# Two graph layers over a 10000 x 10000 matrix: row sums of four column chunks from a second, row-wise load of the matrix, summed by ScalarE; layer two done early for eight chunks instead of ten

## The chip, the cores and the metric

The kernel runs on one core of a Trainium2 chip. The core has TensorE (PE in the profile), VectorE (DVE), ScalarE (ACT), GpSimd (POOL) and SyncE (SP), which work from separate instruction queues and wait for each other by semaphores. The metric is device time in microseconds (us); lower is better. The kernel before takes 2259.56 us (median of three runs, 2259.2 to 2260.81).

## What is computed

```python
def L0(user, item, adj, W_item, b_item, W_user, b_user):
    h = item @ W_item.T + b_item
    b = user @ W_user.T + b_user
    return relu(adj @ h + b)

def L1(x, adj, W, b):
    rowsum = adj.sum(axis=1)
    d = rowsum ** -0.5            # 0 where rowsum is 0
    return ((d[:, None] * adj * d[None, :]) @ x) @ W.T + b

h = maximum(layernorm(x), 0);  x = x + L0(h, item_feat, adj, ...)
h = maximum(layernorm(x), 0);  x = x + L1(h, adj, W, b)
```

`adj` is 10000 x 10000 in float32 (400 MB), every feature matrix 10000 x 128. Layer one needs `adj` times the item features and the row sums of `adj` (the bias `b_item` is scaled by them); layer two needs `adj` times the normalised, scaled result of layer one, with the same row sums in the scale. So `adj` is read at least once whole and once more for the part of layer two that isn't known yet on the first reading.

## The kernel before

**Blocks and chunks.** The rows of `adj` are cut into 20 blocks `b` of 512 (the last has 272), the columns into 20 chunks `k` of 512 (the last holds only 272 that count, and is called the tail chunk). One step is one chunk of one block, stored transposed: a tile `raw` of 128 partitions by 2048 elements (four planes of 128 columns of `adj` by 512 rows), 1 MB. Pass one takes all 20 chunks of every block. Pass two takes, for block `b`, the chunks from `min(b, EARLY)` on.

**Early chunks.** Layer two's features of chunk `k` are finished in pass one during block `k + 1`. A step of pass one with `k < min(b, EARLY)` multiplies its chunk by both feature sets, one into `s_ps` (layer one), one into `part_ps` (the early part of layer two), and pass two then skips it. `EARLY` is 10. The features of early chunks live in SBUF slots of their own (`H2_LO`, `H2_HI`, two slots of 2 KB per partition for each chunk), those of the others are written to memory and loaded again into slots of the item features in pass two.

**Three kinds of step.** In a *native* step (N) PE multiplies `raw` in float32 as it is: four matmuls, which the trace shows as eight instructions of L704. In a *split* step (S) ACT copies `raw` to `a_hi` in a shorter format (L352), DVE subtracts to get `a_lo` (L524), and PE makes three products of four tiles each, twelve matmuls (L712, L714 on `a_hi`, L721 on `a_lo`). A *double* step (D) is a split one whose chunk is an early one: 24 matmuls, one split. `is_native` with `NATIVE_UNTIL` and `STAY_NATIVE` says which chunks of which blocks are native, 69 in pass one and 3 in pass two.

**Row sums.** In every step of pass one DVE adds three planes of `raw` to `acc` (L553) and POOL the fourth to `acc_plane` (L317). At a block's end DVE folds the four (L558 to L562), PE turns the fold into row sums (L736), and DVE copies these to `sums_sb` (L615) at position 3 of the next block.

**Order.** The order of the steps in a block is written out by hand, a string of kinds for each block (`ORDERS`); `order_of` fills in the chunks of each kind in rising order. Every engine walks through all steps in that order. The end work of block `n` (the small products L744 and L746, biases, layer norm) is spread over fixed positions of block `n + 1`: DVE's statistics at positions 10 and 12, ACT's normalisation at position 13 (L392, L399), the load of the next `x` rows at position 8 (L380, on ACT's queue).

**Buffers.** `raw` has five slots, filled by SP (L261); a slot is free when the split, the sum by DVE and the sum by POOL of its chunk are done, or PE is done with a native one. `a_hi` and `a_lo` have two slots each: ACT may split chunk `s` when PE has done with the `a_hi` products of split chunk `s - 2`, and DVE may write `a_lo` when PE has done with all of `s - 2`. Each engine takes its instructions in order, so whatever ACT waits for delays the splits behind it.

## Time and profile before

| | |
|---|---|
| median of three runs | 2259.56 us |
| the profiled execution | 2258.52 us, span of its instructions 2256.7 us |
| PE busy | 2239.2 us (99%), granted clock 0.999 over the span |
| DVE busy | 2102.3 us (93%) |
| ACT busy | 1253.7 us (56%) |
| POOL busy | 553.2 us (25%), in pass one alone |
| moved by DMA | 714.93 MB, mean 317 GB/s |

Pass one ends about 1556 us into the span. The page's strip of 40 slices shows PE at nine tenths or more in all slices but the first, DVE at nine tenths through pass one and eight in pass two. Its row of GB/s stands between 240 and 384 in pass one and around 400 to 413 in pass two. PE's rows overlap a little, since the end of a matmul is modelled; the distance from start to start is what one costs.

### The profile page before, as it was taken

How to read it: one execution, taken by the hardware profiler on the slowest of the kernel's cores; microseconds unless marked ns; L12 is line 12 of the kernel's file. 1: busy time of each engine (PE TensorE's matmuls, PEld its weight loads, DVE VectorE, ACT ScalarE, POOL GpSimd, SP SyncE). 2: the span in 40 equal slices, each digit the busy share in tenths (PEclk: the TensorE clock that was granted, in tenths of full speed). 3: DMA queues.
4: the chain of work that ended last, by engine and by line, in shares of the span. 5: the costliest groups of instructions: out<-in, count | busy, mean ns of one | idle time of the engine just before them, and what ended most of it. 6: DMA issues, size and time to landing. Idle time of an engine off the chain costs nothing.

```text
span 2256.7 us, 26528 instructions
## 1 busy us (share of the span) xinstructions
PE 2239.2 (99%) x9848; PEld 1762.2 (78%) x9848; DVE 2102.3 (93%) x1798; ACT 1253.7 (56%) x1024; POOL 553.2 (25%) x448
## 2 busy tenths in 40 slices
PE   8999999999999999999999999999999999999999
PEld 5666677777778888888888888889788888888887
DVE  7999999999999999999999999998888888888888
ACT  3354444455555455455455455456677676767665
POOL 2443433333323323324324324332000000000000
PEclk9999999999999999999999999999999999999999
DMA  9988877877777767776776776768999999999997
GB/s 384 350 334 312 312 292 303 312 276 275 285 270 264 271 252 256 272 271 241 273 271 240 274 268 244 275 209 332 409 395 402 402 392 400 413 408 411 413 409 300
DMA packets 118208, 714.93 MB, mean 317 GB/s; under 512 B 13120, under 2 KB 14144, under 8 KB 38208
## 3 DMA queue, kind: packets, MB, share of 16 engines
q1 hardware_dynamic: 98928, 679.72, 78.8%
q10 hardware_dynamic: 19152, 33.53, 4.0%
q8 instruction: 77, 1.26, 0.2%
q14 instruction: 51, 0.42, 0.1%
HBM read 695.45 MB, written 17.74 MB: 316 GB/s over the span
## 4 chain that ended last, share of the span: by engine, by line
PE 93%; DVE 3%; ACT 1%; DMA 1%; issue 1%; SPq 0%; ACTq 0%; DVEq 0%
PE s_ps L721 21%; PE s_ps L712 21%; PE s_ps L714 21%; PE s_ps L704 10%; PE part_ps L712 6%; PE part_ps L714 6%; PE part_ps L721 6%; DVE a_lo L524 2%; ACT a_hi L352 1%; DVE acc L553 1%; PE nat L746 1%; PE nat L744 1%; PE nat L766 1%; PE h_ps L736 1%; DMA feat_f<-items 1%
## 5 line engine op out<-in xcount | busy, mean ns | idle before, releaser
L352 ACT ACTIVATE a_hi<-raw 128x2048 fp32r<-128x2048 f32 (+1 forms) x583 | 1091.0, 1877 | 726.9 <-PE s_ps L714 343.5
L524 DVE TENSOR_TENSOR a_lo<-raw,a_hi 128x2048 fp32r<-128x2048 f32 (+3 forms) x583 | 1265.2, 2175 | 124.8 <-ACT a_hi L352 121.5
L712 PE MATMUL s_ps<-a_hi,feat 128*128 128x512 f32 (+1 forms) x2252 | 893.1, 398 | 5.6 <-ACT a_hi L352 5.5
L714 PE MATMUL s_ps<-a_hi,feat 128*128 128x512 f32 (+1 forms) x2252 | 864.2, 385 | 0.0
L317 POOL TENSOR_TENSOR acc_plane<-acc_plane,raw 128x512 f32<-128x512 f32 (+1 forms) x340 | 433.6, 1275 | 974.1 <-DVE a_lo L524 882.4
L553 DVE TENSOR_TENSOR acc<-acc,raw 128x1536 f32<-128x1536 f32 (+1 forms) x360 | 619.6, 1721 | 3.6
L721 PE MATMUL s_ps<-a_lo,feat 128*128 128x512 f32 (+1 forms) x2252 | 602.6, 388 | 5.6 <-DVE a_lo L524 4.7
L712 PEld LDWEIGHTS s_ps<-a_hi,feat 128*128 128x128 f32 x2252 | 423.6, 188 | 101.4 <-issue 17.4
L714 PEld LDWEIGHTS s_ps<-a_hi,feat 128*128 128x128 f32 x2252 | 423.8, 188 | 93.4 <-issue 13.1
L721 PEld LDWEIGHTS s_ps<-a_lo,feat 128*128 128x128 f32 x2252 | 411.9, 188 | 107.1 <-DVE a_lo L524 28.3
L704 PE MATMUL s_ps<-raw,feat_f 128*128 128x512 f32 (+1 forms) x576 | 256.2, 591 | 0.4 <-DMA raw<-adj 0.4
L712 PE MATMUL part_ps<-a_hi,feat 128*128 128x512 f32 (+1 forms) x580 | 220.6, 382 | 0.0
L714 PE MATMUL part_ps<-a_hi,feat 128*128 128x512 f32 (+1 forms) x580 | 220.6, 382 | 0.0
L704 PEld LDWEIGHTS s_ps<-raw,feat_f 128*128 128x128 f32 x576 | 108.8, 190 | 112.5 <-issue 107.4
L721 PE MATMUL part_ps<-a_lo,feat 128*128 128x512 f32 (+1 forms) x580 | 151.0, 382 | 0.0
L712 PEld LDWEIGHTS part_ps<-a_hi,feat 128*128 128x128 f32 x580 | 108.9, 188 | 21.1
L714 PEld LDWEIGHTS part_ps<-a_hi,feat 128*128 128x128 f32 x580 | 108.9, 188 | 21.0
L721 PEld LDWEIGHTS part_ps<-a_lo,feat 128*128 128x128 f32 x580 | 107.0, 188 | 21.0
L329 POOL TENSOR_TENSOR tmp<-tmp,bu_sb 128x128 f32<-128x128 f32 x80 | 96.5, 1228 | 16.6 <-ACT tmp L424 16.6
L383 ACT ACTIVATE root<-rec 128x12 f32<-128x12 f32 (+2 forms) x21 | 4.4, 211 | 93.1 <-DVE rec L594 93.1
L412 ACT ACTIVATE s_t<-s_ps 128x512 f32<-128x512 f32 (+1 forms) x20 | 11.7, 584 | 59.4 <-PE part_ps L721 55.0
L362 ACT ACTIVATE feat<-feat_f 128x512 fp32r<-128x512 f32 x39 | 24.0, 620 | 27.4 <-DMA feat_f<-items 27.4
(69 smaller groups left out, 716.2 us busy)
## 6 DMA issues: line engine op xcount, KB each, us to landing
raw<-adj SPq DMA_DIRECT2D x624, 1024.0 KB, 6.7
raw<-adj_last SPq DMA_DIRECT2D x30, 544.0 KB, 4.6
x_and_d<-x1d ACTq DMA_DIRECT2D x20, 258.0 KB, 5.2
x_in<-x_and_d ACTq DMA_DIRECT2D x20, 258.0 KB, 10.2
feat_f<-items SPq DMA_DIRECT2D x20, 256.0 KB, 9.7
x_in<-xs ACTq DMA_DIRECT2D x20, 256.0 KB, 4.2
out<-res ACTq DMA_DIRECT2D x20, 256.0 KB, 7.5
part_of_second<-res ACTq DMA_DIRECT2D x18, 256.0 KB, 2.0
```

Of the source, the lines that this page charges most:

```text
L317: nc.gpsimd.tensor_tensor(plane, plane, raw[:, st.slot, 3 * n:4 * n], ALU.add).then_inc(plane_summed, 1)
L329: nc.gpsimd.tensor_tensor(tmp[:, c], tmp[:, c], bu_sb[:], ALU.add).then_inc(bias_ready, 1)
L352: nc.scalar.activation(a_hi[:, st.s % SPLIT, 0:st.width], raw[:, st.slot, 0:st.width], ACT.Copy).then_inc(a_hi_ready, 1)
L362: nc.scalar.activation(feat[c.hi][:], feat_f32[c.lo][:], ACT.Copy).then_inc(feat_hi_ready, 1)
L524: nc.vector.tensor_tensor(a_lo[:, st.s % SPLIT, 0:width], raw[:, st.slot, 0:width], a_hi[:, st.s % SPLIT, 0:width].bitcast(f32), ALU.subtr ...
L553: nc.vector.tensor_tensor(here, here, planes_of(st), ALU.add).then_inc(summed, 1)
L704: last = nc.tensor.matmul(out_, feat_f32[lo][:, t], raw[:, st.slot, t * n:t * n + n], start=opens and t == 0, stop=closes and t == C - 1)
L712: nc.tensor.matmul(out_, feat[lo][:, t], high[:, t * n:t * n + n], start=opens and t == 0, stop=False)
L714: last = nc.tensor.matmul(out_, feat[hi][:, t], high[:, t * n:t * n + n], start=False, stop=False)
L721: last = nc.tensor.matmul(out_, feat[hi][:, t], low[:, t * n:t * n + n], start=False, stop=closes and not st.tail and t == C - 1)
L736: last = nc.tensor.matmul(sums_ps[:, c:c + 1], total[:, c * P:(c + 1) * P], ones[:], start=True, stop=True)
L744: nc.tensor.matmul(nat[:, c * F:(c + 1) * F], s_t[:, c * P:(c + 1) * P], wi_sb[:], start=True, stop=False)
```

## The change

`EARLY` goes from 10 to 8. The 8 KB per partition that this frees hold `rows_in`. For blocks 1 to 18 the chunks 12 to 15 (kind Q in the order strings) are no longer summed by DVE and POOL. They are still split and multiplied like any S step. Instead ACT loads the same four chunks of `adj` a second time, by rows (128 rows by 2048 columns, 1 MB, on ACT's DMA queue, four per block), and a copy with an accumulating output gives the row sums of 128 rows at once (`row_sums`). There is one `rows_in` buffer, so a load waits for the sum before it. DVE adds the two parts where it copied before. Five chunks that were native become split (`NATIVE_UNTIL`), and all order strings are new.

```diff
-EARLY = 10
+EARLY = 8
+ROW_SUMMED = (12, 13, 14, 15)
+ROW_AT = {6: 0, 10: 1, 14: 2, 18: 3}
-NATIVE_UNTIL = {9: 10, 8: 8, 7: 7, 6: 7, 5: 6, 4: 5, 3: 3, 2: 3}
+NATIVE_UNTIL = {9: 10, 8: 8, 7: 7, 6: 6, 5: 5, 4: 4, 3: 3, 2: 1}
+def by_rows(b, k):
+    return 1 <= b < NB - 1 and k in ROW_SUMMED
 ORDERS = [
-    "NSNSSSNSNSNSNSNSSNNS",
+    "NSSNSNSSNSNSSNNSNSNS",
...
-    "NSDSSSSDDSDDDDSSDSDD",
-    "NSDSSSSDDSDDDDSSDSDD",
-    "SSSDSSNSDDDDDDDSSDDS",
+    "NSQDSSDDDSDQSDDQSDQS",
+    "NSDQSSSDQDDQQDDDSSDS",
+    "NSSSSSDSSDDSDSDDSDDS",
 ]
...
+            def load_rows_of_adj(i):
+                if i:
+                    act.wait_ge(rows_added, i)
+                act.dma_start(rows_in[:], adj_rows[i // C, i % C]).then_inc(rows_loaded, 16)
+
+            def add_rows(b, c):
+                i = C * (b - 1) + c
+                act.wait_ge(rows_loaded, 16 * (i + 1))
+                if b >= 3:
+                    act.wait_ge(sums_saved, b - 1)
+                nc.scalar.activation(rows_in[:], rows_in[:], ACT.Copy,
+                                     accum_out=row_sums[:, b % 2, c:c + 1]).then_inc(rows_added, 1)
...
+                if 1 <= st.turn < NB - 1 and st.pos in ROW_AT:
+                    add_rows(st.b, ROW_AT[st.pos])
+                if 1 <= st.turn < NB - 1 and st.pos - 1 in ROW_AT and C * (st.b - 1) + ROW_AT[st.pos - 1] + 1 < C * (NB - 2):
+                    load_rows_of_adj(C * (st.b - 1) + ROW_AT[st.pos - 1] + 1)
+                if st.turn == 0 and st.pos == 17:
+                    load_rows_of_adj(0)
...
-                if st.pos == 0:
+                if st.pos == 0 or st.by_rows:
                     return
...
-                    nc.vector.tensor_copy(sums_sb[:], sums_ps[:, 0:C]).then_inc(sums_saved, 1)
+                    if 1 <= n < NB - 1:
+                        dve.wait_ge(rows_added, C * n)
+                        nc.vector.tensor_tensor(sums_sb[:], sums_ps[:, 0:C], row_sums[:, n % 2],
+                                                ALU.add).then_inc(sums_saved, 1)
+                    else:
+                        nc.vector.tensor_copy(sums_sb[:], sums_ps[:, 0:C]).then_inc(sums_saved, 1)
```

On ACT, in block 18 (from the copy of the block before's result to the root of the layer norm), this is the kernel before; `a_hi<-raw` is a split, `x_in<-xs` the load of the next rows of `x`:

```order
L412 ACTIVATE s_t<-s_ps 128x512
L416 ACTIVATE res<-part_ps 128x512
L352 ACTIVATE a_hi<-raw 128x2048
L420 DMA part_of_second<-res 128x512
L352 ACTIVATE a_hi<-raw 128x2048 x3
L424 ACTIVATE tmp<-bi_sb,sums_sb 128x128 x4
L352 ACTIVATE a_hi<-raw 128x2048 x3
L380 DMA x_in<-xs 128x512
L352 ACTIVATE a_hi<-raw 128x2048 x3
L383 ACTIVATE root<-rec 128x12
```

The same stretch after, where `rows_in,row_sums<-rows_in` is a row sum and `rows_in<-adj_rows` the load for the next one:

```order
L365 ACTIVATE a_hi<-raw 128x2048 x3
L451 ACTIVATE tmp<-bi_sb,sums_sb 128x128 x4
L365 ACTIVATE a_hi<-raw 128x2048
L388 ACTIVATE rows_in,row_sums<-rows_in 128x2048
L365 ACTIVATE a_hi<-raw 128x2048
L381 DMA rows_in<-adj_rows 128x2048
L365 ACTIVATE a_hi<-raw 128x2048
L407 DMA x_in<-xs 128x512
L365 ACTIVATE a_hi<-raw 128x2048 x2
L388 ACTIVATE rows_in,row_sums<-rows_in 128x2048
L365 ACTIVATE a_hi<-raw 128x2048
L410 ACTIVATE root<-rec 128x12
```

A row sum stands between two splits at positions 6 and 10, and the load of `x` stands on ACT's queue behind a 1 MB load.

On DVE, at the start of block 19 (272 rows, so a split is 128x1088), before; `a_lo` is the low part, `acc` the column sums, `tmp<-acc,tmp` the end of block 18's fold:

```order
L562 TENSOR_TENSOR tmp<-acc,tmp 128x512
L524 TENSOR_TENSOR a_lo<-raw,a_hi 128x1088 x2
L548 TENSOR_TENSOR acc_plane<-raw 128x272
L550 TENSOR_TENSOR acc<-raw 128x3x272
L524 TENSOR_TENSOR a_lo<-raw,a_hi 128x1088
```

And after:

```order
L595 TENSOR_TENSOR tmp<-acc,tmp 128x512
L557 TENSOR_TENSOR a_lo<-raw,a_hi 128x1088
L581 TENSOR_TENSOR acc_plane<-raw 128x272
L583 TENSOR_TENSOR acc<-raw 128x3x272
L557 TENSOR_TENSOR a_lo<-raw,a_hi 128x1088
```

The block's only native step has moved from position 6 to position 0; behind it DVE's list in block 19 has the same instructions as before, since this block isn't summed by rows.

On ACT, at the very start (`feat<-feat_f_1_50` makes the item features of chunk 1 ready for split steps), before:

```order
L362 ACTIVATE feat<-feat_f_0_49 128x512
L352 ACTIVATE a_hi<-raw 128x2048
L362 ACTIVATE feat<-feat_f_1_50 128x512
L362 ACTIVATE feat<-feat_f_10_59 128x512
L352 ACTIVATE a_hi<-raw 128x2048
```

And after:

```order
L375 ACTIVATE feat<-feat_f_0_49 128x512
L375 ACTIVATE feat<-feat_f_1_50 128x512
L365 ACTIVATE a_hi<-raw 128x2048 x2
L375 ACTIVATE feat<-feat_f_10_59 128x512
```

The features of chunk 1 now come ahead of the first split.

## Rows read from the trace of the kernel before

**Rows 1.** The page, part 1 and the granted clock.

```profile
PE 2239.2 (99%) x9848; PEld 1762.2 (78%) x9848; DVE 2102.3 (93%) x1798; ACT 1253.7 (56%) x1024; POOL 553.2 (25%) x448
...
PEclk9999999999999999999999999999999999999999
```

**Rows 2.** The waits, PE's: engine, line waited for, us in total, times, longest.

```profile
PE s_ps L712 <- ACT a_hi L352: 5.5, 4, 3.5
PE s_ps L721 <- DVE a_lo L524: 4.7, 8, 1.5
```

**Rows 3.** The chain in block 4, in order of time: start us, us, what.

```profile
312.32 3.43 PE s_ps L704 x8
...
320.30 0.91 PE part_ps L721 x4
...
323.93 3.43 PE s_ps L704 x8
```

**Rows 4.** Windows: blocks 0, 1, 11, 19; last row pass two's block 0.

```profile
5.70:79.60 73.90, 65.00 (x203) 38.75 (x204) 66.25 (x62) 31.68 (x29) 25.22 (x18) 0.98 1.00 394
79.60:145.20 65.60, 65.60 (x240) 42.81 (x240) 64.41 (x65) 28.30 (x32) 24.74 (x22) 1.00 0.90 345
...
1084.50:1168.90 84.40, 84.40 (x380) 68.99 (x379) 80.95 (x71) 43.34 (x39) 28.95 (x22) 1.00 0.73 263
1506.50:1555.80 49.30, 48.57 (x381) 47.76 (x379) 46.09 (x70) 27.99 (x39) 16.46 (x22) 1.00 0.74 254
1555.80:1614.80 59.00, 58.84 (x247) 44.44 (x248) 47.15 (x51) 40.49 (x39) 4.84 (x5) 1.00 1.02 407
```

**Rows 5.** Groups by form in block 11.

```profile
L524 DVE TENSOR_TENSOR a_lo<-raw,a_hi 128x2048 fp32r<-128x2048 f32 x19 | 43.7, 2302 | 3.0 <-ACT a_hi L352 3.0
L352 ACT ACTIVATE a_hi<-raw 128x2048 fp32r<-128x2048 f32 x19 | 36.4, 1916 | 27.3 <-PE part_ps L714 11.3 <-PE s_ps L714 10.8 <-DVE x1d L625 4.2
L553 DVE TENSOR_TENSOR acc<-acc,raw 128x1536 f32<-128x1536 f32 x18 | 31.6, 1757 | 0.0
```

**Rows 6.** Timeline of ACT, block 0: start us, us, instruction, idle before.

```profile
11.44 1.91 ACT L352 ACTIVATE a_hi<-raw 128x2048 fp32r<-128x2048 f32 x1 [1.88 <-DMA raw<-adj]
15.25 0.63 ACT L362 ACTIVATE feat<-feat_f 128x512 fp32r<-128x512 f32 x1 [1.90 <-DMA feat_f<-items]
```

**Rows 7.** Timeline of DVE, block 0.

```profile
75.29 1.20 DVE L524 TENSOR_TENSOR a_lo<-raw,a_hi 128x1024 fp32r<-128x1024 f32 x1
```

**Rows 8.** Timeline of DVE, start of block 19 and its norms.

```profile
1506.80 1.29 DVE L524 TENSOR_TENSOR a_lo<-raw,a_hi 128x1088 fp32r<-128x1088 f32 x1 [0.43 <-PE part_ps L721]
...
1509.28 1.28 DVE L524 TENSOR_TENSOR a_lo<-raw,a_hi 128x1088 fp32r<-128x1088 f32 x1
...
1511.40 1.28 DVE L524 TENSOR_TENSOR a_lo<-raw,a_hi 128x1088 fp32r<-128x1088 f32 x1
...
1537.34 0.17 DVE L610 TENSOR_TENSOR shift<-neg_mean,rs 128x8 f32<-128x8 f32 x1
```

**Rows 9.** Timeline of ACT, position 13 of block 19.

```profile
1537.54 0.50 ACT L392 ACTIVATE res<-x1d,shift,rs 128x128 f32<-128x128 f32 x1 [2.04 <-DVE shift L610]
...
1540.64 1.09 ACT L352 ACTIVATE a_hi<-raw 128x1088 fp32r<-128x1088 f32 x1
```

**Rows 10.** Timeline of PE, position 14 of block 19.

```profile
1541.79 0.39 PE L712 MATMUL s_ps<-a_hi,feat 128*128 128x272 f32 x1 [0.47 <-ACT a_hi L352]
```

**Rows 11.** Timeline of ACT in block 13, positions 6 and 7.

```profile
1021.97 1.92 ACT L352 ACTIVATE a_hi<-raw 128x2048 fp32r<-128x2048 f32 x1 [2.35 <-PE s_ps L714]
1024.68 1.92 ACT L352 ACTIVATE a_hi<-raw 128x2048 fp32r<-128x2048 f32 x1 [0.80 <-PE s_ps L714]
```

**Rows 12.** DMA issues in block 1 and, last two rows, pass two: KB, us to landing.

```profile
raw<-adj SPq DMA_DIRECT2D x20, 1024.0 KB, 5.6
...
raw<-adj SPq DMA_DIRECT2D x231, 1024.0 KB, 8.1
x_in<-x_and_d ACTq DMA_DIRECT2D x18, 258.0 KB, 10.4
```

## What was predicted before the changed kernel ran

> **What bounds the kernel now.** I read the page's busy times first. PE is busy 2239.2 of 2256.7 us at full granted clock [rows 1]: at most 17.5 us of the span are idle on PE. The waits of PE say where the visible part lies: 5.5 us for a high part, 4.7 us for a low part [rows 2], and the longest single wait, 3.5 us, is the start of the program. So nearly every microsecond must come out of PE's own work, and a change on DVE, ACT or the DMA queues can only lose time where it makes one of them later than PE.
>
> The chain in block 4 gives PE's prices. A native step is 3.43 us. The last products of a double step start at 320.30 and last 0.91, the split step behind them ends where the next native one starts, 323.93: 323.93 - 321.21 = 2.72 us for a split step, 5.44 for a double one [rows 3]. Its four low products take 0.91, so the high ones take 1.81.
>
> The windows show who is next. In blocks 0, 1 and 11 DVE is busy 66.25 of 73.9, 64.41 of 65.6 and 80.95 of 84.4 us, in block 19 46.09 of 49.3, ACT about half of each; the DMA engines are full in block 0 (394 GB/s) and in pass two (407), at 0.90 in block 1 and 0.73 in block 11 [rows 4]. DVE is the second limit all through pass one: a step of it costs DVE 2.30 us of split and 1.76 us of sum, together more than PE's 2.72 [rows 5], and native steps, which need no split, pay for that with 3.43 - 2.72 = 0.71 us of PE each.
>
> **The change part by part.** The sums are made against the profiled execution, 2258.52 us (its span and 1.8 us around it); the median of the three runs lies 1.04 us above it.
>
> *Native steps.* `NATIVE_UNTIL` turns five of them into split ones (chunk 2 in blocks 1 and 2, chunks 4, 5, 6 in blocks 4, 5, 6). 5 x 0.71 = 3.55 us less on PE. This is the one term that shortens the path by itself. It can't be more, and it is 0 only if the lost steps turn into waits.
>
> *Early chunks.* 21 double steps lose their second product: one in block 9, two in each of blocks 10 to 19. Pass two gets 21 steps more, of 2.72 us each (the two of block 19 of 272 columns, 1.5 us each). PE's work only moves. Pass two already runs with the DMA engines full [rows 4] and its loads land 8.1 us after issue [rows 12], and PE hardly waits there; steps more per block dilute the other transfers of a block, so its rate doesn't rise. Nothing either way, except in block 19.
>
> *DVE and POOL.* 72 sums of 1.76 us leave DVE (127 us), 26 splits of 2.30 us join it (5 native ones, 21 in pass two). DVE gets some 7 us of air per block in blocks 1 to 18. PE doesn't wait for DVE in those blocks now, so the air is worth 0 to 1 us; I take 0.
>
> *The row sums on ACT.* 72 copies of 128x2048. The nearest row is the split, the same shape, 1.92 us [rows 5]; the accumulator read is not in the trace. I take 1.92 and keep 3.8, twice as much, as the far end. ACT has idle time, but not everywhere: in a run of split steps only 0.80 us lies between two splits [rows 11]. The split of 1024.68 starts when PE is done with the high products of the chunk two before; PE then wants its result after 0.91 + 2.72 = 3.63 us, and has it after 1.92, so 1.7 us are in hand. At position 6 of the new order for blocks 11 to 18 (third split in a row) the row sum starts 0.80 us before the next split could, ends 1.12 after, and leaves 0.6 us. At positions 10, 14 and 18 double or native steps on PE give more room. Behind a waiting row sum stand all later splits, for which DVE and then PE wait; the load of `x` is behind a 1 MB load on the same queue, and DVE's statistics at position 10 wait for it. That load of `x` is asked for at position 8, and two steps lie between; I take 0.
>
> *The loads.* 75.5 MB more in blocks 1 to 18, four of 1.05 MB per block. Block 1 moved 345 GB/s x 65.6 us = 22.6 MB; with 4.2 more in 64.9 us it would be 413 GB/s, where block 0 had 394 and pass two 407 [rows 4]. So block 1 is at the limit. At 394 GB/s it takes 68.0 us, 3.1 more; if the five slots of `raw` carry it over, nothing, as in pass two, where loads of 8.1 us instead of 5.6 [rows 12] cost PE nothing. Block 2 is a few per cent below. I take 0.5 us and keep 0 and 4.
>
> On this limit the Trainium skill speaks against the change: "DMA: Bandwidth & Descriptors", in the section "Where 436 GB/s comes from", puts the limit of memory per core at about 358 GB/s for transfers from memory, the share when both cores of a pair stream. The trace has 407 GB/s over 59 us [rows 4], with one core at work, so here the measurement decides, and the limit is above that share. Were it 358, block 1 would take 26.8 MB / 358 GB/s = 75 us, some 10 more.
>
> *The start.* Item features of chunk 1 now are made ready ahead of the first split. ACT then waits for their load, which lands after 11.44 (the first chunk to be split) and before 15.25 (the next item load in the old order) [rows 6]: I take 1.3 us of delay for the first split. But in block 0 DVE is the bound: it is idle 7.65 us of 73.9 [rows 4], which is the time until its first split at 13.35. Its list to the last low part, 75.29 + 1.20 [rows 7], is now longer by one conversion of 0.7 us and starts later, about 0.8 us in all. On the other side, the old order ends in two native steps behind the last long wait for a low part, the new one has a split step later and only one native behind it. Together I get -0.7 us, with -1.5 and +1.3 as ends.
>
> *Block 19.* This block is not summed by rows, so DVE keeps all its work, while PE loses two second products, 3.0 us. What sets the pace there is a chain over DVE and ACT. In the old order it runs: first low part at 1506.80, then 2.48 us to the next, 2.12 per step [rows 8], the norms' two parts among them, to the end of L610 at 1537.51 [rows 8]; then eight activations on ACT from 1537.54 and the split at 1540.64, 1.09 long [rows 9]; PE waited for exactly this and started position 14 at 1541.79 [rows 10], 35.3 us after the block's start. In the new order the native step stands ahead, at position 0, so one more split lies in the chain before the norms (2.12 instead of 1.0, +1.1 us), and the first low part need not wait for the block's start but for the double step at position 18 of block 18, 1.6 us earlier. Position 14 starts at 35.3 - 0.5 = 34.8 us. PE has four double steps ahead of it where there were seven, so it arrives 4.5 us earlier, and waits 4.5 us there and at positions 11 and 13. Behind it stand four double steps, one split step and the tail, one second product of 1.5 us more than the 14.0 us before. The block takes 34.8 + 15.5 = 50.3 us against 49.3: 1.0 us more, where the arithmetic of PE alone says 3.0 less. This is +4.0 us on the sum. Its ends: 0, if the chain has more air than I see, and 5.
>
> *Sum.* -3.55 - 0.7 + 0.5 + 4.0 = +0.25: 2258.8 us for a profiled execution, and 2258.8 + 1.04 = 2259.8 for the median. I say 2259.6.
>
> **The rivals.**
>
> A, *PE arithmetic holds*: block 19 and the loads cost nothing, and the start gives its 1.5. Then -3.55 - 1.5 = -5.1 and, with up to 1 us of small waits gone, 2259.6 - 5.1 - 0.5 = 2254.0. For it: PE's records before show almost no waits [rows 2], so the orders are tight. Against it: the row of 0.47 us idle in block 19 [rows 10] is on the chain that doesn't shorten.
>
> B, *ACT's queue becomes the bound (slower)*. Place: the row sums at position 6 of blocks 11 to 18 and their like in the earlier blocks. With 0.6 us left there, it decides as soon as the row sum takes more than 2.5 us, or its load lands more than about ten us after issue: in block 11 the load asked for at position 7 is wanted at 10, after a double, a split and a double step less ACT's delay, about 10 us. At 3.8 us per row sum PE waits 1.3 us in each of 18 blocks: +23 us, 2283. If instead loads take 12 us, ACT is late by 2 and PE by some 0.8 us at one place in a block, +14, 2274. For it: a load of a quarter of the size on the same queue took 10.4 us in pass two [rows 12]. Against it: there the engines were full, at 0.73 they are not [rows 4].
>
> C, *the loads bound the first blocks*: blocks 1 to 3 lose 3 us each, because at full engines the second queue takes half of the turns and `raw` lands too late: +9, 2268. For it: 413 GB/s wanted. Against it: only in block 1, and DVE gives slots back earlier there.
>
> D, *the change doesn't do what it says*: DVE is not relieved since it waits for ACT's row sums at position 3. The last of them is asked for at position 18, five steps before. It would cost like B; I give it no chance of its own.
>
> **How the numbers follow.** My forecast has 0.60, A 0.14, B 0.13, C 0.13. The forecast's own spread, from the ends of the terms, is 2255.5 to 2264. A measurement of this kernel tells 0.2%, 4.5 us, from no change. Faster by more than that means under 2255.0: nearly all of A, and a little of the forecast, 0.15. Slower means above 2264.1: B and C with little missing, 0.24. The same: 0.61. The range for eight in ten reaches from 2254.5 to 2269, which leaves out half of A and most of B.
>
> **What would show it.** Right: PE busy falls by 3 to 4 us, no wait of PE for a high part in blocks 1 to 18, block 19 around 50 us with PE idle at position 13 or 14 for ACT, DVE well under nine tenths in blocks 11 to 18, the row sum at 1.9 to 2.1 us, row loads landing within 6 to 9 us. Block 1 at 400 GB/s or more with a few tenths of waits. Wrong: block 19 at 46 to 47 us (then A), waits `a_hi<-raw` behind a row sum whose load is late (B), PE waiting for `raw` in blocks 1 to 3 (C), or pass two longer by more than the 21 steps.

## The result: 0.46% slower, with the profile after

The changed kernel takes 2269.93 us (median of six runs, 2267.39 to 2273.68), the kernel before, six runs on the same chip, 2259.38 (2258.57 to 2260.81). The ratio is 1.0046, with a 95% interval of 1.0034 to 1.0059: 10.5 us slower. The profiled execution took 2268.33 us with a span of 2266.5, 9.8 us of span more than before; the other 0.7 us is that the median lies 1.6 us above its profiled execution now, and lay 0.9 above it before.

Busy times, the clock and the DMA totals on the page of the changed kernel:

```profile
PE 2240.9 (99%) x9868; PEld 1770.6 (78%) x9868; DVE 2047.5 (90%) x1752; ACT 1435.8 (63%) x1194; POOL 473.5 (21%) x376
...
PEclk9999999999999999999999999999999999999999
...
DMA packets 132178, 812.53 MB, mean 358 GB/s; under 512 B 14672, under 2 KB 15696, under 8 KB 40528
```

Against [rows 1], DVE is relieved by 55 us and POOL by 80, ACT has 182 more. PE's busy time is 1.7 us up, although 3.55 us of its work are gone: a matmul at a lower clock counts as busy for longer, and there are more of them in block 0 and in block 19 (below). Idle, PE is 25.6 us of the span now and was 17.5.

Where the time went is read from windows of both traces at the same boundaries of the work: blocks 1 to 3, 4 to 9, 10 to 18, 19 with 20 (the first block of pass two), and the rest of pass two. Columns: window, its length, then busy us and instructions of PE, PE's weight loads, DVE, ACT and POOL, the granted clock, the DMA engines' share and GB/s. Before:

```profile
79.60:283.60 204.00, 204.00 (x763) 136.73 (x763) 198.95 (x195) 90.18 (x100) 78.94 (x66) 1.00 0.86 324
283.60:746.90 463.30, 463.14 (x1947) 352.50 (x1946) 451.49 (x414) 230.04 (x226) 166.28 (x132) 1.00 0.75 284
746.90:1506.50 759.60, 759.60 (x3412) 620.86 (x3411) 729.85 (x633) 391.40 (x354) 260.74 (x198) 1.00 0.71 259
1506.50:1614.80 108.30, 107.41 (x627) 92.20 (x626) 93.24 (x120) 68.48 (x77) 21.30 (x27) 1.00 0.89 338
1614.80:2256.00 641.20, 636.21 (x2886) 517.62 (x2884) 561.54 (x376) 440.65 (x238) 0.00 (x0) 1.00 0.99 396
```

After, with block 0 first and blocks 19 and 20 apart:

```profile
5.70:80.80 75.10, 66.34 (x204) 40.16 (x205) 67.39 (x62) 30.98 (x30) 25.21 (x18) 0.93 1.02 402
80.80:286.10 205.30, 203.38 (x770) 137.89 (x769) 187.27 (x186) 117.78 (x126) 75.45 (x54) 1.00 0.96 379
286.10:744.70 458.60, 458.45 (x1948) 352.59 (x1948) 420.84 (x392) 279.85 (x276) 134.95 (x108) 1.00 0.90 345
744.70:1457.10 712.40, 711.77 (x3196) 579.91 (x3195) 668.36 (x594) 456.39 (x423) 214.61 (x162) 1.00 0.88 327
1457.10:1510.70 53.60, 48.03 (x357) 46.43 (x355) 48.18 (x72) 28.77 (x40) 17.62 (x22) 0.97 0.76 270
1510.70:1569.40 58.70, 58.55 (x247) 44.54 (x248) 48.21 (x53) 41.63 (x41) 4.93 (x5) 1.00 1.00 400
1569.40:2266.00 696.60, 690.59 (x3138) 565.57 (x3136) 606.25 (x397) 479.12 (x259) 0.00 (x0) 1.00 0.99 395
```

PE's arithmetic says what each stage should have done: native steps less at 0.71 us, second products less or more at 2.72 (1.5 in block 19).

| stage | before | after | PE's arithmetic | lost |
|---|---|---|---|---|
| block 0 (before: [rows 4]) | 73.95 | 75.08 | 0 | 1.1 |
| blocks 1 to 3 | 203.9 | 205.4 | -1.4 | 2.9 |
| blocks 4 to 9 | 463.3 | 458.6 | -4.85 | 0.2 |
| blocks 10 to 18 | 759.6 | 712.4 | -49.0 | 1.8 |
| blocks 19 and 20 | 108.3 | 112.3 | -3.0 | 7.0 |
| rest of pass two | 641.9 | 697.1 | +54.7 | 0.5 |

(The ends differ from the windows by a few tenths; they are the starts of each block's first matmul.) The work moved as the arithmetic says. Against the 3.55 us of native steps 13.5 us were lost, half of it in blocks 19 and 20. (Each figure of the table is from one profiled execution; how far such figures scatter is said with the experiments.) In those, PE's busy time fell by 0.8 us where its work fell by 3.0 (107.41, now 48.03 + 58.55); in block 0 it grew by 1.3 us, at a granted clock of 0.93 instead of the 0.98 of [rows 4].

Who PE waited for, in blocks 1 to 3 (the same view of before has no row there):

```profile
PE s_ps L759 <- DVE a_lo L557: 0.8, 1, 0.8
PE s_ps L766 <- POOL a_hi L315: 0.7, 2, 0.4
PE s_ps L750 <- ACT a_hi L365: 0.7, 1, 0.7
```

and in blocks 19 and 20:

```profile
PE s_ps L759 <- DVE a_lo L557: 3.2, 5, 1.6
PE s_ps L750 <- ACT a_hi L365: 2.5, 2, 2.2
```

The row sums themselves are two instructions each in the trace (all rows of their line; min, median and max in ns, first and last start, form):

```profile
L388 ACT ACTIVATE rows_in<-rows_in x72: 1891/1902/1922, 96.4 to 1448.5; 128x2048 f32<-128x2048 f32 x72
L388 ACT ACTIVATION_READ_ACCUMULATOR rows_in<-rows_in x72: 180/185/195, 98.2 to 1450.3; 128x1 f32 x72
its engine sat idle before it (us, times) until:
  DMA rows_in<-adj_rows: 7.9, 4
```

2.09 us in all, and a load came too late for one only 4 times in 72. The page's loads:

```profile
raw<-adj SPq DMA_DIRECT2D x643, 1024.0 KB, 7.5
rows_in<-adj_rows ACTq DMA_DIRECT2D x72, 1024.0 KB, 6.9
```

**Block 19, step by step.** DVE at the boundary from block 18 to 19 (the block's first matmul is at 1457.10; start, duration, instruction):

```profile
1453.73 1.76 DVE L586 TENSOR_TENSOR acc<-acc,raw 128x1536 f32<-128x1536 f32 x1
1455.53 0.69 DVE L591 TENSOR_TENSOR tmp<-acc,acc_plane 128x512 f32<-128x512 f32 x1
1456.25 0.69 DVE L593 TENSOR_TENSOR tmp<-acc,tmp 128x512 f32<-128x512 f32 x1
1456.98 0.69 DVE L595 TENSOR_TENSOR tmp<-acc,tmp 128x512 f32<-128x512 f32 x1
1457.58 1.28 DVE L557 TENSOR_TENSOR a_lo<-raw,a_hi 128x1088 fp32r<-128x1088 f32 x1
```

The block's first low part starts 0.5 us after the block's first matmul, since block 18's last sum and its fold stand ahead of it. From there the chain ran at the pace of [rows 8]. ACT reached the normalisation, and PE the wait for the split behind it:

```profile
1489.51 0.50 ACT L419 ACTIVATE res<-x1d,shift,rs 128x128 f32<-128x128 f32 x1 [2.94 <-DVE shift L643]
...
1492.61 1.09 ACT L365 ACTIVATE a_hi<-raw 128x1088 fp32r<-128x1088 f32 x1
```

```profile
1490.73 0.77 PE L759 MATMUL s_ps<-a_lo,feat 128*128 128x272 f32 x4 [0.55 <-DVE a_lo L557]
1493.75 0.48 PE L750 MATMUL s_ps<-a_hi,feat 128*128 128x272 f32 x1 [2.25 <-ACT a_hi L365]
```

Position 14 starts 36.65 us after the block (35.3 before, [rows 10]). And it starts slow: this matmul shows 0.48 us, where the one that followed the wait before the change shows 0.39 [rows 10]. Windows of the wait and of the six us behind it:

```profile
1489.00:1494.00 5.00, 2.21 (x15) 1.77 (x14) 2.81 (x6) 4.49 (x11) 0.77 (x1) 0.99 0.75 206
1494.00:1500.00 6.00, 6.00 (x37) 6.00 (x37) 5.34 (x6) 2.98 (x5) 1.53 (x2) 0.72 0.66 223
```

PE was busy 2.21 of the first 5 us, and the mean granted clock of the 6 us behind them was 0.72. The double step there took 4.64 us instead of 3.01. What the steps of this block took beyond the pace of their like, from start to start: 1.0 us at position 8, 1.9 at 11, 3.1 at 13 (4.61 us for a step of 1.51), all three by waiting, and 1.6 at 14 by the clock.

### The profile page after: what moved, and what is told of

Read it like the earlier page. It is cut to its first block, busy times and chain, and to the rows that moved or that the text cites. A ratio compares the mean times of both kernels' runs of the same rounds, so it can differ in the third digit from the quotient of the medians.

```text
span 2266.5 us, 26719 instructions
## 1 busy us (share of the span) xinstructions
PE 2240.9 (99%) x9868; PEld 1770.6 (78%) x9868; DVE 2047.5 (90%) x1752; ACT 1435.8 (63%) x1194; POOL 473.5 (21%) x376
## 3 DMA queue, kind: packets, MB, share of 16 engines
q1 hardware_dynamic: 102240, 701.28, 79.7%
## 4 chain that ended last, share of the span: by engine, by line
PE 88%; DVE 5%; ACT 3%; issue 2%; DMA 2%; SPq 0%; ACTq 0%; POOL 0%; DVEq 0%
PE s_ps L759 21%; PE s_ps L750 20%; PE s_ps L752 20%; PE s_ps L742 8%; PE part_ps L750 5%; PE part_ps L752 5%; PE part_ps L759 5%; DVE a_lo L557 3%; ACT a_hi L365 2%; DVE acc L586 2%; DMA raw<-adj 1%; PE nat L784 1%; PE nat L782 1%; PE nat L804 1%; PE h_ps L774 1%
## 5 line engine op out<-in xcount | busy, mean ns | idle before, releaser
L365 ACT ACTIVATE a_hi<-raw 128x2048 fp32r<-128x2048 f32 (+1 forms) x609 | 1138.9, 1876 | 629.9 <-PE s_ps L752 311.5
L557 DVE TENSOR_TENSOR a_lo<-raw,a_hi 128x2048 fp32r<-128x2048 f32 (+2 forms) x609 | 1322.9, 2179 | 178.6 <-ACT a_hi L365 172.3
L750 PE MATMUL s_ps<-a_hi,feat 128*128 128x512 f32 (+1 forms) x2356 | 934.1, 398 | 9.2 <-ACT a_hi L365 8.8
L752 PE MATMUL s_ps<-a_hi,feat 128*128 128x512 f32 (+1 forms) x2356 | 905.8, 386 | 0.0
L759 PE MATMUL s_ps<-a_lo,feat 128*128 128x512 f32 (+1 forms) x2356 | 629.9, 388 | 9.4 <-DVE a_lo L557 8.0
L331 POOL TENSOR_TENSOR acc_plane<-acc_plane,raw 128x512 f32<-128x512 f32 (+1 forms) x268 | 351.4, 1311 | 995.6 <-DVE a_lo L557 906.0
L750 PEld LDWEIGHTS s_ps<-a_hi,feat 128*128 128x128 f32 x2356 | 444.5, 189 | 110.2 <-issue 20.5
L752 PEld LDWEIGHTS s_ps<-a_hi,feat 128*128 128x128 f32 x2356 | 444.8, 189 | 96.0 <-issue 12.2
L586 DVE TENSOR_TENSOR acc<-acc,raw 128x1536 f32<-128x1536 f32 (+1 forms) x288 | 493.3, 1713 | 4.2 <-DMA raw<-adj 2.3
L750 PE MATMUL part_ps<-a_hi,feat 128*128 128x512 f32 (+1 forms) x496 | 189.7, 384 | 0.0
L752 PE MATMUL part_ps<-a_hi,feat 128*128 128x512 f32 (+1 forms) x496 | 189.7, 384 | 0.0
L388 ACT ACTIVATE rows_in<-rows_in 128x2048 f32<-128x2048 f32 x72 | 137.0, 1903 | 7.9 <-DMA rows_in<-adj_rows 7.9
L750 PEld LDWEIGHTS part_ps<-a_hi,feat 128*128 128x128 f32 x496 | 93.8, 189 | 18.1
L752 PEld LDWEIGHTS part_ps<-a_hi,feat 128*128 128x128 f32 x496 | 93.7, 189 | 18.0
## 6 DMA issues: line engine op xcount, KB each, us to landing
x_in<-x_and_d ACTq DMA_DIRECT2D x20, 258.0 KB, 10.5
```

The costliest lines, as they stand in the source:

```text
L331: nc.gpsimd.tensor_tensor(plane, plane, raw[:, st.slot, 3 * n:4 * n], ALU.add).then_inc(plane_summed, 1)
L365: nc.scalar.activation(a_hi[:, st.s % SPLIT, 0:st.width], raw[:, st.slot, 0:st.width], ACT.Copy).then_inc(a_hi_ready, 1)
L388: nc.scalar.activation(rows_in[:], rows_in[:], ACT.Copy, accum_out=row_sums[:, b % 2, c:c + 1]).then_inc(rows_added, 1)
L557: nc.vector.tensor_tensor(a_lo[:, st.s % SPLIT, 0:width], raw[:, st.slot, 0:width], a_hi[:, st.s % SPLIT, 0:width].bitcast(f32), ALU.subtr ...
L586: nc.vector.tensor_tensor(here, here, planes_of(st), ALU.add).then_inc(summed, 1)
L750: nc.tensor.matmul(out_, feat[lo][:, t], high[:, t * n:t * n + n], start=opens and t == 0, stop=False)
```

## The experiments

All ratios are against the kernel before, run beside it on the same chip. Block times are from one profiled execution of each, and they scatter: in the eight kernels whose blocks 1 to 3 are those of the changed kernel (itself and experiments 1, 4, 6, 7, 8, 10 and 13) these take 205.2 to 208.4 us together, and pass two behind its first block, the same work in all kernels with `EARLY` 8, differs by 3.4 us. The medians are of four to six runs, with intervals of 3 to 4 us to either side.

**1. Block 19's order as two chunks were simply taken from the old one.**

```diff
-    "NSSSSSDSSDDSDSDDSDDS",
+    "SSSDSSNSDDDSDDDSSSDS",
```

> The changed kernel with another order of the last block of pass one: N at position 6 as before, D at 12, 13 and 14 (the string is the old one with two D turned into S). Theory 'chain': block 19 took 53.6 us instead of the 50.3 I had, because the norm chain starts 1.8 us later than I had it (the fold of block 18 ends at 1457.6, the block starts at 1457.1) and because PE, idle 3.0 us for ACT at position 13, comes back at a lower clock (0.72 granted in 1494 to 1500), 1.6 us. With D at 13 and N at 6 the chain is one split shorter and PE has 3 us more cover: block 19 at 50 to 51 us, total 3 us less than the changed kernel, some 2267 against 2269.9. Rival 'work': DVE's list is the bound over the whole block whatever the order: 53 us again, no change.

Measured: 2269.09 us, 1.0043 [1.0026, 1.006]. Its blocks 19 and 20:

```profile
1457.70:1507.10 49.40, 46.43 (x356) 44.90 (x354) 46.75 (x69) 28.74 (x39) 16.51 (x22) 1.00 0.73 253
1507.10:1568.30 61.20, 59.34 (x248) 44.22 (x248) 49.69 (x56) 41.72 (x41) 4.79 (x5) 1.00 1.02 412
```

Block 19 is 4.2 us shorter, at full clock, and block 20 2.5 us longer. Position 14 starts about where it did, 36.8 us after the block's start; of the 4.2 us some 1.5 are the clock, which didn't fall this time, and the rest is that two double steps fewer stand behind it. More than half is given back behind the block, where the DMA engines are full.

**2. and 3. Row loads without their bytes; row sums without their work.** The first keeps all sums, and loads 16 of 2048 columns after the first load; the second keeps all loads and sums 16 columns.

```diff
-                act.dma_start(rows_in[:], adj_rows[i // C, i % C]).then_inc(rows_loaded, 16)
+                w = C * R if i == 0 else 16
+                act.dma_start(rows_in[:, 0:w], adj_rows[i // C, i % C][:, 0:w]).then_inc(rows_loaded, 16)
```

```diff
-                nc.scalar.activation(rows_in[:], rows_in[:], ACT.Copy,
+                nc.scalar.activation(rows_in[:, 0:16], rows_in[:, 0:16], ACT.Copy,
```

> The changed kernel, but each row load after the first brings 16 columns instead of 2048 (so the row sums are not those of the matrix); ACT's sums and all waits stay. Theory 'loads': blocks 1 to 3 took 2.9 us more than PE's arithmetic (65.8, 68.6, 70.9 us), and the spread between runs, 2267.4 to 2273.7, comes from transfers at the limit. Expect blocks 1 to 3 at 65, 67.8 and 70 us, the profiled time 2.5 to 3.5 us less, the median 4 to 6 us less (2264 to 2266) and the runs as close together as those of before. Theory 'ACT': the row sum itself delays splits, and nothing changes (2269 to 2270).

> The changed kernel with full row loads, but ACT's sum takes 16 columns of 2048 (so the row sums are not those of the matrix). Theory 'loads': no change but for a few tenths, blocks 1 to 3 still at 66, 68.5 and 71 us, total within 1 us of 2269.9. Theory 'ACT': a row sum holds ACT 2.6 us (1.90 of its row and about 0.7 after it, which the profile shows as 'issue'), which delays the splits in blocks 1 to 10: 3 us less.

Measured: 2269.12 us, 1.0042 [1.0027, 1.0057], without the bytes; 2269.76, 1.0039 [1.0026, 1.0053], without the work. Neither is what costs the 10 us. In blocks 1 to 3 they do something: 205.4 us become 204.5 without the loads and 203.8 without the sums, of the 2.9 lost, and both lie under all eight profiles with the full loads and sums. Of the three stalls there, block 1's at position 17 stays in both (0.8 us in the changed kernel, 1.5 and 1.6 in these), block 2's at 18 (0.6 us, with 0.3 more at 19) goes in either, block 3's at 16 goes only without the sums. Block 1's is no measure of either: over the same eight profiles its step takes 2.8 to 3.7 us. No run leaves out both. In blocks 10 to 18 neither changes anything. Both also show block 19 with the same 3.1 us of waiting at position 13 and a different clock behind it:

```profile
1490.00:1500.00 10.00, 7.21 (x55) 6.92 (x55) 7.87 (x8) 7.85 (x15) 2.99 (x4) 1.00 0.73 224
```

without the loads (the double step takes 3.01 us, the block 52.2), and without the sums (5.61 us, the block 54.3)

```profile
1489.00:1499.00 10.00, 7.75 (x42) 7.56 (x41) 6.33 (x7) 5.67 (x11) 2.02 (x4) 0.66 0.70 234
```

so the same waits are followed by 0 to 2.6 us lost by the clock. Experiments 4, 8 and 9 have this block unchanged too, with position 14 at the same place to 0.1 us: the double step there takes 4.65, 4.44 and 5.61 us. The six us behind the wait in experiment 9:

```profile
1492.20:1498.20 6.00, 5.99 (x27) 5.99 (x28) 4.46 (x5) 3.24 (x6) 1.54 (x2) 0.52 0.61 214
```

**4. The features of chunk 1 made ready behind the first split, as before.**

```diff
-        conversions.append(Conversion(1, k, max(0, first.g - 2), first.g))
+        conversions.append(Conversion(1, k, 1 if k == 1 else max(0, first.g - 2), first.g))
```

> The changed kernel with the conversion of item chunk 1 behind the first split again (place 1 instead of 0). Theory 'start': the first split begins at 11.4 us instead of 12.56, the clock rises earlier (0.76 instead of 0.55 in 14 to 20 us), and block 0 ends 1.0 to 1.5 us earlier, total 1 us less. Rival 'DMA in block 0': the DMA engines move 402 to 417 GB/s through block 0 and set its end, so the start is made up for: block 0 ends at 80.8 as now, no change.

Measured: 2271.08 us, 1.0048 [1.0033, 1.0063], block 0 at 74.9 against 75.1. The later start (first split at 12.56 us instead of the 11.44 of [rows 6]) shows no cost: block 0 doesn't end earlier without it by more than it scatters (experiment 8).

**5. The early chunks alone.** The kernel before with `EARLY` 8 and the double steps that this ends turned to split ones in its own orders; no row sums, no change of natives.

```diff
-EARLY = 10
+EARLY = 8
-    "NSSDSSDDDDNSDSSSDDDS",
-    "NSDSSSSDDDSDDDDSDSSD",
-    "NSDSSSSDDSDDDDSSDSDD",
-    "SSSDSSNSDDDDDDDSSDDS",
+    "NSSDSSDDDDNSDSSSDDSS",
+    "NSDSSSSDDSSDDDDSDSSS",
+    "NSDSSSSDDSSDDDSSDSDS",
+    "SSSDSSNSDDDSDDDSSSDS",
```

> The kernel before with EARLY = 8 alone: in blocks 9 to 19 one or two D of the old order strings become S, natives as before, DVE and POOL sum every chunk, no row loads. Theory 'two halves': the early chunks cost and the row sums earn. PE's work only moves, but DVE's list of a block of 9 to 18 (80.9 us) stays while PE's falls to 79.0: these nine blocks take about 81 us instead of 79.1, +18 us, and block 19 about 49.5, +3.2. Total about 2280. Rival 'row sums cost': without the second load and ACT's sums the kernel is at or below the changed one, 2262 to 2270.

Measured: 2298.37 us, 1.0174 [1.0157, 1.0191]: 39.8 us slower than before. Its window of blocks 10 to 18, and PE's waits in that window:

```profile
745.00:1490.00 745.00, 722.55 (x3202) 582.14 (x3200) 728.47 (x633) 390.77 (x353) 261.29 (x198) 0.99 0.74 265
```

```profile
PE s_ps L721 <- DVE a_lo L524: 20.8, 17, 2.1
```

A block takes 82.6 us in the mean where PE's arithmetic gives 79.0 (84.4 less 5.44), nine times 3.6 lost; DVE is busy 0.98 of the window (728.47 of 745 us) and sets the pace. The second products that left were what PE did while DVE caught up. Blocks 19 and 20 lose another 6 (111.5 us instead of 105.3). So this part of the change costs 40 us by itself, and the rest of it earns 29 of them back. 31 us come back in blocks 10 to 18 (743.4 us here, 712.4 in the changed kernel), where no native step was removed; there it is the row sums with their new orders. The row sums without the change of `EARLY` were not run: their buffer takes the memory that it frees.

**6. and 7. Block 19 with less work on DVE.** In the first its chunks 12 to 15 are not summed at all; in the second they are summed by rows on ACT, as in the other blocks, from padded loads, in an order of block 18's manner. The first line below is in both; of the second the guards of its loads and the padding are left out.

```diff
-    return 1 <= b < NB - 1 and k in ROW_SUMMED
+    return 1 <= b < NB and k in ROW_SUMMED
...
-    "NSSSSSDSSDDSDSDDSDDS",
+    "NSSSQQDQQDDSDSDDSDDS",
```

> The changed kernel, its order kept, but in block 19 chunks 12 to 15 are summed by nobody (the row sums of that block lack them). This takes 4 x 0.92 us from DVE's list between position 4 and position 8 and nothing from ACT or PE. Theory 'DVE chain': the norms end 3.7 us earlier, at +28.7 us in block 19 instead of +32.4, PE's waits at positions 8, 11 and 13 shrink from 6.1 to about 3 us and no clock dip follows: block 19 at 49 to 50 us. Rival 'PE or ACT': ACT's eight activations at position 13 are what counts and they come after position 12 of PE anyway: 52 us or more. Total: 3 to 4 us less if nothing is given back; with the order of the other experiment 2.4 of 4.1 us came back in the next block, so 1.5 to 4.

```diff
-    "NSSSSSDSSDDSDSDDSDDS",
+    "NSSQDSSQDDDQQDDDSSDS",
...
-                if 1 <= st.turn < NB - 1 and st.pos in ROW_AT:
+                if 1 <= st.turn < NB and st.pos in ROW_AT:
...
```

> The changed kernel with the row sums by ACT in block 19 too (padded to four full loads, the result is complete), and the order of that block after the pattern of blocks 11 to 18 (D at 13 and 14, N at 0). Theory 'DVE chain': block 19 at 47 to 49 us instead of 53.6. If the transfers at the head of pass two are the next limit, its first block takes 60 to 61 us instead of 58.7 and the total falls by 2 to 3 us; if not, by 5: 2265 to 2268. Rival: ACT is now late (four sums of 2.0 us in a block of 48), block 19 above 50.

Measured: 2268.88 us, 1.0044 [1.0029, 1.0059], and 2270.05, 1.0051 [1.0036, 1.0066]. Block 19 falls from 53.6 to 50.4 and 50.6 us, blocks 19 and 20 together from 112.3 to 109.5 and 111.1. In the first position 14 starts 34.95 us after the block instead of 36.65:

```profile
1492.80 0.40 PE L750 MATMUL s_ps<-a_hi,feat 128*128 128x272 f32 x1 [2.25 <-ACT a_hi L365]
```

The wait at position 8 is gone and that at 11 is 1.1 us instead of 1.9; the norms on DVE end 30.7 us after the block instead of 32.4. (I had expected 28.7.) The wait at 13 is as long as before, since PE reaches it earlier too, but the clock didn't fall behind it. So of the 3.2 us 1.7 are the shorter way to the normalisation and 1.5 the clock. DVE's list is part of the chain that sets this block. The medians hardly follow; a gain of 1 to 3 us is at the edge of what they can tell.

**8. Block 0 in its old order.**

```diff
-    "NSSNSNSSNSNSSNNSNSNS",
+    "NSNSSSNSNSNSNSNSSNNS",
```

> The changed kernel with the old order string of block 0, which also puts the conversion of item chunk 1 behind the first split. Theory 'order of block 0': block 0 at 73.9 to 74.2 us instead of 75.1 and block 1 as before (65.0), total 1 to 2 us less. Rival 'the loads bound block 0': 402 to 417 GB/s and the engines full, so the end of block 0 is fixed by its 26 MB and the extra row load: 75 us again.

Measured: 2271.72 us, 1.0055 [1.004, 1.007]; block 0 takes 75.2. By itself no gain. Over all profiles block 0 took 74.7 us in the mean of seven with the old string (73.95 to 75.78) and 75.5 of nine with the new one (74.44 to 76.59), a difference as small as the scatter, with the DMA engines full. And it isn't shown to be the order's: six of the seven also lack the first row load, which the changed kernel starts at position 17 of block 0, and the seventh, this run, has it and takes 75.2. In this run's profile block 1 took 69.0 us instead of 65.8, for which I have no cause.

**9. Blocks 0 to 3 as in the kernel before.** Row sums from block 4 on, chunk 2 of blocks 1 and 2 native again (`FB` is the first block with row sums; the indices of its loads and the array of rows follow and are left out).

```diff
+FB = 4
-NATIVE_UNTIL = {9: 10, 8: 8, 7: 7, 6: 6, 5: 5, 4: 4, 3: 3, 2: 1}
+NATIVE_UNTIL = {9: 10, 8: 8, 7: 7, 6: 6, 5: 5, 4: 4, 3: 3, 2: 3}
-    return 1 <= b < NB - 1 and k in ROW_SUMMED
+    return FB <= b < NB - 1 and k in ROW_SUMMED
-    "NSSNSNSSNSNSSNNSNSNS",
-    "NSNSQQNNSQNQNSSNSSND",
-    "NSDQNSQNSNNQNSNSQNSD",
-    "NSDQSNQSNNDNQSNSQNSD",
+    "NSNSSSNSNSNSNSNSSNNS",
+    "NSSSNNSNSSNNNSNNSSDS",
+    "NSSSNSSNDNNSNSNNSNSD",
+    "SSNDSSSNNNSNDSNSSNSD",
...
```

> The changed kernel, but blocks 0 to 3 as in the kernel before (old order strings, chunk 2 native again in blocks 1 and 2, sums by DVE); row sums by ACT and the second load only in blocks 4 to 18. Theory 'early blocks': blocks 0 to 3 took 280.5 us in the changed kernel against 277.9 before, and with a mean of some 3 us more over the other profiles of its kind; they return to 278, total 2.5 to 4 us less (2266 to 2267.5) though 1.4 us of native work is back, and the runs lie within 3 us again. Rival 'elsewhere': no change of the median (2269 to 2271).

Measured: 2266.07 us, 1.0035 [1.0021, 1.005], the best version of the changed kernel. Its blocks 1 to 3:

```profile
80.50:284.40 203.90, 203.90 (x763) 136.61 (x762) 199.12 (x196) 90.70 (x101) 81.03 (x66) 1.00 0.88 328
```

as before to a tenth, without an idle us on PE. It gives up the 1.4 us of two native steps and saves the 2.9 lost, 1.5 in all; the medians differ by 3.9 with intervals that overlap, and the profile has 1.1 us more in blocks 19 and 20 (113.4) by the lower clock shown above.

**10. and 11. Cover for block 19.** Experiment 7 with double steps gathered ahead of the waits; and this together with 9 and, in block 10, the order of block 11.

```diff
-    "NSSSSSDSSDDSDSDDSDDS",
+    "NSSDQQSSQDDDDDDDSSQS",
```

> The changed kernel with block 19 summed by rows too and another order there: D at 9 to 15, so that PE has 3 us steps while DVE does the norms (position 10), and one D at 3. Theory 'cover': by DVE's list the norms end 29 us into the block and PE waits under 1 us for the split behind them: block 19 at 46.5 us (arithmetic 46.3) against 50.6 with the other order and 53.6 in the changed kernel. Block 20 then takes 60 to 61 instead of 58.7, its loads being at 400 to 411 GB/s. Total 5 us less, 2264 to 2266. Rival 'given back': what block 19 gains the next block loses, total within 1.5 us of 2269.9.

> Both: blocks 0 to 3 as before, row sums in blocks 4 to 19, the covering order in block 19, block 10 with the order of 11. If the losses add up: 2269.9 - 3 - 5 - 0.8 = 2261, with 2259 to 2264 as the span of what I would believe. Rival 'given back': above 2265.

Measured: 2272.67 us, 1.0061 [1.0046, 1.0076], and 2267.51, 1.0041 [1.0026, 1.0056]. My cover was wrong: with it block 19 takes 53.6 us, the waits are at positions 8, 11, 13, 14, 18 and 19, 0.7 to 2.1 us each, and block 20 takes 60.9. The second was to come to 2261 if all losses added up; it didn't. In it block 10 went from 79.87 to 79.05 us, the 0.8 us that a split step at position 12 had cost there: with a double one in its place PE has work while ACT normalises.

**12. One more native step less in blocks 4, 5, 6, 7 and 9**, on top of 11, to turn DVE's air into PE time; the order strings of these blocks change with it and are left out.

```diff
-NATIVE_UNTIL = {9: 10, 8: 8, 7: 7, 6: 6, 5: 5, 4: 4, 3: 3, 2: 3}
+NATIVE_UNTIL = {9: 9, 8: 7, 7: 6, 6: 5, 5: 4, 4: 4, 3: 3, 2: 3}
...
```

> The same with one native step less in each of blocks 4, 5, 6, 7 and 9, where DVE is busy 64 to 74 of 72 to 80 us and has air for one more split of 2.3 us. Theory: PE's work falls by 5 x 0.71 = 3.5 us and nothing else changes: 3 to 3.5 us below the run before it, about 2258, level with the kernel before (2259.4) or just below. Rival 'air is in the wrong place': blocks 4 to 7 keep their times because PE waits for DVE at the place of the lost native step.

Measured: 2277.54 us, 1.0083 [1.0068, 1.0098]: ten us worse than 11. Block 6 went from 75.7 to 79.2, block 9 from 79.7 to 83.3, block 4 from 72.1 to 74.2. PE now waits for splits there, 2.9 us in block 6 and 2.5 in block 9. The air in DVE's busy share is not where these steps would need it.

**13. A shorter normalisation in block 19.** At position 13 one activation of 128x512 for each feature set in place of four of 128x128, with one row's scale for all. The order is the changed kernel's; in the diff the loops over the four, which then are empty, are left out.

```diff
+                        if turn == NB - 1:
+                            last = nc.scalar.activation(part_out, x1d[:, 0:C * F], ACT.Relu,
+                                                        scale=rs[:, C:C + 1], bias=shift[:, C:C + 1])
...
+                        if turn == NB - 1:
+                            last = nc.scalar.activation(total, x_in[:, 0:C * F], ACT.Relu,
+                                                        scale=rs[:, 0:1], bias=shift[:, 0:1])
...
```

> The changed kernel, but at position 13 of block 19 ACT normalises with one activation of 128x512 for each of the two feature sets instead of four of 128x128 (one row's scale for all, so the result is wrong there): 1.1 us instead of 3.15. PE, DVE and the loads are untouched. Theory 'norm chain': PE's wait at position 13 falls from 3.2 to 1.2 us, the clock doesn't dip behind it, block 19 takes 49.9 to 51.5 us instead of 53.6 (in profiles with a dip) or 52.2 (without), and the next block stays at 58.7 to 59.5. Rival 'DVE list': DVE, not ACT, holds position 13, the wait stays above 2.5 us.

Measured: 2268.01 us, 1.0041 [1.0026, 1.0055]. PE's waits in its blocks 19 and the first of 20 (the changed kernel's rows are above, with totals of 3.2 and 2.5):

```profile
PE s_ps L765 <- DVE a_lo L563: 3.4, 6, 1.6
PE s_ps L756 <- ACT a_hi L365: 0.9, 2, 0.6
```

The wait at position 13 halves, 3.1 to 1.4 us, and the clock doesn't fall. Block 19 takes 50.4 us, 3.2 less: 1.6 by the wait and 1.6 by the clock. The first part shows that the chain runs through the normalisation. That the shorter wait kept the clock up isn't shown by it, since experiment 2 has the full wait and no fall. Block 20 takes 60.7, so 2.0 of it are given back.

**14. The best parts together**: 9, block 10's order, ACT's sums in block 19 with the order of 6.

> Blocks 0 to 3 as in the kernel before, row sums by ACT in blocks 4 to 19, the order of block 19 kept from the changed kernel with Q at 4, 5, 7 and 8, block 10 with the order of 11. Against the run with only blocks 0 to 3 taken back (2266.1): blocks 19 and 20 together 110 us instead of 113.4, as in the run that left those sums out (109.5), if ACT's four sums fit there. Total 2262 to 2264: better than the changed kernel, still above the kernel before. Rival: ACT's sums at 6, 10 and 14 delay the splits of 272 rows, whose steps give PE only 1.5 us: blocks 19 and 20 at 112 us or more, total 2265 to 2267.

Measured: 2266.58 us, 1.0033 [1.002, 1.0046], the same as 9 alone, where I had expected 2262 to 2264; blocks 19 and 20 take 53.8 and 60.8. No version came to the kernel before.

## Why the prediction missed

2269.9 was measured for 2259.6, 0.9 us above the end of the range, and on the side that had 0.24. The step that failed is the one for block 19, put at +4.0 and measured +7.0; the loads and the start add 4.2 us between them. The terms:

- **Native steps, -3.55: held where it can be read.** Blocks 4 to 9 came out at -4.7 where the arithmetic (three natives and one second product less) says -4.85.
- **Early chunks, "nothing either way, except in block 19": right only in company.** Alone they cost 39.8 us (experiment 5). I read that PE's work only moves; what moved with it was the time in which DVE catches up. In the changed kernel the row sums pay for it in blocks 11 to 18: PE shows no wait there, and a block is 5.33 us shorter where I had 5.44, a term mis-sized by 0.1 (0.9 us over eight). The other 0.9 of the 1.8 is block 10, 0.8 of it the stall at position 12 to 13 (11).
- **Block 19, the term that failed most.** Predicted 50.3 us and +4.0 on the sum, measured 53.6, and with block 20, +7.0. The mechanism was right: the wait stands at position 13, behind the normalisation, with smaller ones at 8 and 11. Two sizes were off. I let the chain's first low part start 1.3 us ahead of the block's first matmul; it started 0.5 behind it, because block 18's last sum and fold (L586 to L595) stand ahead on DVE. That is 1.8 us, and position 14 came at 36.65 instead of 34.8. And PE left its waits with a lower clock, which the sum had at nothing: 1.6 us. Less 0.2 by which the remaining steps were shorter than my 15.5, these make the 3.3 between 50.3 and 53.6. My worse end for the term was 5; it came to 7. The clock's part is one execution's: it was 0 to 2.6 us in the other profiles.
- **Loads, +0.5 with 4 as the far end: 2.9.** Blocks 1 to 3 lost it, at 379 GB/s; block 1 moved 25.8 MB in 65.8 us (392 GB/s), not at the limit all the time. Experiments 2 and 3: 0.9 us go with the bytes, 1.6 with ACT's sums (the two overlap, since block 2's stall goes with either), and block 1's stall with neither. So it was wrong to put a price on the loads alone; ACT's row sums, taken at 0 in the sum, had a part. All of it goes when loads, sums, orders and natives of these blocks are taken back together (9). Whether block 1's stall is by the string or by the native step that left isn't settled.
- **The start, -0.7: +1.1.** The first split was 1.1 us later, as computed (1.3), but no cost of it shows (4), and the gain that I gave the new order didn't come. What the 1.1 us are stays open: the order, the first row load and scatter of a us are all in it (8).
- **Row sums on ACT, 1.92 us: 2.09** (1.90 and 0.185 for the accumulator's read), inside the bounds, and the 0.6 us in hand at position 6 were enough: PE shows no wait in blocks 11 to 18.
- **DVE, "well under nine tenths in blocks 11 to 18": not so, and not by my own rows.** Four sums of 1.76 us off 80.95 leave 73.9 of a block of 79.0, which is 0.94; in the trace a block has DVE busy for 74.50 of 79.10 us. The block got shorter almost as much as DVE's list, so DVE's idle time per block grew only from 3.45 to 4.6 us.
- **Pass two, 0: 0.5**, less than it scatters.

The misses, in us: start 1.8, blocks 1 to 3 2.4, blocks 4 to 9 0.2, blocks 10 to 18 1.8, blocks 19 and 20 3.0, pass two 0.5, median against profile 0.6. That is 10.3 us; from the sum's 2259.8 to 2269.9 it is 10.1, the rest is rounding.

Of the signs of being right, the row sum's length, the landing of its loads and the place of PE's wait came. PE busy rose by 1.7 us instead of falling by 3 to 4, PE waited for a high part once in blocks 1 to 3 (0.7 us) and once in block 10 (0.6), and block 1 ran at 392 GB/s with 0.4 us idle.

Of the rivals, C had the nearest time, 2268, and the wrong cause: the loads' bytes taken away give back 0.9 us there. B is refuted by experiment 3 (without the sums' work blocks 10 to 18 take the same 712 us), A by the stage table. D did not happen: in the trace nothing but ACT's own next split ever stood behind a row sum, 0.5 us once.

On memory the Trainium skill, "DMA: Bandwidth & Descriptors", section "Where 436 GB/s comes from", has 358 GB/s as the limit of memory per core, worked out there as half of what two cores share; the changed kernel moved 395 GB/s over 697 us of pass two and 402 in block 0. With that rule, blocks 1 to 3 could not have been done in 205.4 us (77.7 MB / 358 GB/s = 217). The trace decides against it as a limit for one core alone.

**What stays open.** Why block 20 gets longer where block 19 is changed. It takes 58.7 us in the changed kernel, 60.7 to 62.2 in experiments 1, 5, 10, 11, 12, 13 and 14, 60.5 in 7, and 59.1 in 6, the one in which neither DVE nor ACT sums chunks 12 to 15 of block 19. It is no mere giving back: in 10 and 14 block 19 gained nothing and block 20 is longer all the same. In 1 and 13 the stalls are at block 20's first steps, where the DMA engines are full (400 to 412 GB/s) and DVE folds block 19; in 10 and 11 the mean granted clock of its first 4 us was 0.58 and 0.61. No run separates the fold, the loads and the kind of block 19's last steps.

## What to carry to other kernels

Where two engines share the load almost evenly, work moved out of a stage takes its cover with it: before counting it as neutral, ask which engine was catching up under it, as DVE was here in blocks 10 to 19. A relief must reach every such stage; the one block that lost its cover and got no relief gave, with the block behind it, half of the loss. That relief there would have paid isn't shown: experiments 7, 11 and 14 gave it on ACT, and took no less than the versions without it. In a chain through a boundary, count the previous stage's last instructions on that engine first. And where a wait on TensorE becomes longer than any before, add a range for the clock, here 0 to 2.6 us, and look for the gain again one block later before believing it.

## What the runs showed of the hardware

- **The clock falls after a short wait, but not always.** Before, PE's idle at this place was 0.47 us long [rows 10], with the clock of the block at 1.00 [rows 4]. With 3.1 us of waiting, following 1.9 us at position 11, the mean granted clock of the next 6 us was 0.72 in three kernels (the changed one, 4 and 8), 0.52 in two (3 and 9) and 1.00 in one (2), all with the same block 19; below 1.00 it is a mix of the levels 2.4 and 1.2 GHz. It cost 1.4 to 1.6 us, 2.6 us and nothing. With 1.4 us of waiting at position 13 (13), and with the wait at 11 shortened to 1.1 us (6), it was 1.00, in one profile each. The Trainium skill, "TensorE: Matmul & The Clock Gate", section "What's actually happening", says that a gate sets the clock by how busy the array has been of late; that the same waiting may or may not be followed by a lower clock is what these six profiles add. The changed kernel's runs spread wider, 6.3 us against 2.2 before; the clock may have a part in that, as may the scatter of block 0 and of blocks 1 to 3, and none of it was tested.
- **An accumulating output costs a second instruction**: `ACTIVATION_READ_ACCUMULATOR`, 0.185 us, behind each activation of 1.90 us (128x2048), which is as long as without it (1.92 for the split of the same shape, [rows 5]).
- **Row-wise 1 MB loads on a second queue landed about as fast as the others**: 6.9 us against 7.5 over the whole kernel, 8.5 against 7.8 in blocks 1 to 3, where the engines moved 379 GB/s.
